# Gated linear attention and a mixture of experts: both loops written out on the four compute engines

## Chip, cores and metric

One core of one Trainium2 chip. The time is that of the device in microseconds, the median of several executions; lower is better.

## The reference

```python
# B = 16 sequences, T = 512 tokens, D = 128; H = 8 heads; E = 8 experts, top 4, and a shared one twice as wide
q = _l2norm((x @ Wq).reshape(B, T, H, D))
k = _l2norm((x @ Wk).reshape(B, T, H, D))
v = (x @ Wv).reshape(B, T, H, D)
alpha = sigmoid(x @ Wg).reshape(B, T, H, D)
def step(S, qkva):                          # over the T tokens
    q_t, k_t, v_t, a_t = qkva
    S = a_t[..., None] * S + k_t[..., None] * v_t[:, :, None, :]
    return S, einsum('bhkv,bhk->bhv', S, q_t)
x = _layernorm(x + scan(step, S0, (q, k, v, alpha)) @ Wo)

h = x @ lin0_w + lin0_b
h = _swiglu(h, swi1_w1, swi1_b1, swi1_w2, swi1_b2)      # silu(h @ w1 + b1) * (h @ w2 + b2)
topv, topi = top_k(softmax(h @ gate_w.T), 4)            # topv scaled to the sum 1
routed = sum over the chosen e of topv_e * (silu(h @ exp_w1[e]) * (h @ exp_w3[e])) @ exp_w2[e]
shared = silu(h @ sh_w1) * (h @ sh_w3) @ sh_w2
h = (routed + shared) @ lin1_w + lin1_b
h = _swiglu(h, swi2_w1, swi2_b1, swi2_w2, swi2_b2)
x = _layernorm(x + h)
```

## The kernel before

The attention stage takes the 16 batches one after the other, each in 4 slots, one for a pair of heads; the scan over tokens is worked out in chunks of 128 tokens by matmuls. A slot P works on the scores of pair P while the projections of pair P + 1 and the outputs of pair P - 1 are woven in between. The expert stage takes 16 tiles of 512 tokens, in pairs, and in each tile 8 experts and 2 halves of the shared one. Every engine has its own program; they meet at semaphores, each of which counts up over the whole run, so that a wait in a loop waits for a count worked out from the loop's index. On TensorE, ScalarE, VectorE and GpSimd the first and the last batch are written out, and batches 1 to 14 are one loop whose body is a whole batch; in the expert stage the first pair of tiles is written out (on all but GpSimd also the last), and the pairs between are a loop. SyncE, which issues the transfers, has loops of its own.

Of the kernel before, what the change touches and what calls it, by code (L numbers as in the profile page):

```python
# [5 lines left out]
def gated_linear_attention_and_moe_block(  # L6
# [56 lines left out]
    B, T, D = x.shape  # L63
# [22 lines left out]
    with ctx:  # L86
# [207 lines left out]
        def await_count(eng, s, count):  # L294

            if not (isinstance(count, int) and count <= 0):
                eng.wait_ge(s, count)
# [12 lines left out]
        def block_product(eng, ops, par, P, n):  # L310

            m = 2 ** n
            if n == 0:
                eng.wait_ge(pj_evac, P * 8 + 6)
            else:

                before, count = (tot_pool, P * 2 + n) if n <= 2 else (tot_done, P * 5 + n - 2)
                eng.wait_ge(before, count)
            src = tot(par, m).rearrange("p (n two) -> p n two", two=2)
            ops.tensor_tensor(tot(par, 2 * m), src[:, :, 0], src[:, :, 1], ALU.mult).then_inc(tot_pool if n < 2 else tot_done, 1)  # L320
# [18 lines left out]
        def slots(b, first, last):  # L339
            for p in range(NP):  # L340
                yield p, b * NP + p, not (first and p == 0), not (last and p == NP - 1)
# [102 lines left out]
        @block.gpsimd  # L444
        def _(pool):
            pool_setup(pool)
            for i in range(2):
                nc.gpsimd.memset(at_sb[i][:, :, :], 0.0).then_inc(at_zero, 1)

            def norms(par, P):  # L450

                await_count(pool, ss_full, P * 2)
                def low_square(n):
                    pool.wait_ge(sq_full, P * 4 + n + 1)
                    pool.wait_ge(sq_top, P * 4 + n + 1)
                    nc.gpsimd.tensor_tensor(sq_lo[:, n, :], sq_sb[:, n % 2, :], sq_hi[:, n, :], ALU.subtract).then_inc(sq_done, 1)  # L456

                def inverse_norms(i):

                    pool.wait_ge(ss_evac, P * 2 + i + 1)  # L460
                    nc.gpsimd.tensor_tensor(rn_sb[par][:, i, :, :].rearrange("p h c -> p (h c)"), ss_sb[:, i * G:(i + 1) * G],  # L461
                                            expo[:, 0:G], ALU.pow).then_inc(rn_done, 1)

                for n in range(2 * HP - 1):
                    low_square(n)
                inverse_norms(0)
                low_square(2 * HP - 1)

                await_count(pool, q1_done, (P - 1) * 3)
                await_count(pool, k_up, (P - 1) * 6)  # L470
                await_count(pool, q_up, (P - 1) * 6)
                await_count(pool, s_done, (P - 1) * HP * (NC - 1))
                block_product(pool, nc.gpsimd, par, P, 0)
                inverse_norms(1)
                block_product(pool, nc.gpsimd, par, P, 1)

            def ln_rstd(n):

                pool.wait_ge(ve_done, n + 1)
                nc.gpsimd.tensor_tensor(rstd[:, :], ve[:, :], expo[:, 0:NC], ALU.pow).then_inc(rstd_done, 1)  # L480

            def body(b, first=False, last=False):
                for p, P, has_prev, has_next in slots(b, first, last):
                    if has_next:
                        norms((p + 1) % 2, P + 1)
                    if p == 1 and not first:
                        ln_rstd(b - 1)

            norms(0, 0)
            body(0, first=True)  # L490
            with pool.Fori(1, B - 1) as b:
                body(b)
            body(B - 1, last=True)
            ln_rstd(B - 1)

            def low_gc(n, par, e):

                k = n * NE + e
                pool.wait_ge(a_gc, k + 1)
                nc.gpsimd.tensor_tensor(gc_part[1][(par * NE + e) % 4], gc[(par * NE + e) % 4], gc_part[0][(par * NE + e) % 4].bitcast(fp32), ALU.subtract).then_inc(p_gc, 1)  # L500

            def ffn(b, first=False):
                for par in range(2):
                    for e in range(NE):
                        low_gc(b + par, par, e)
                        if e == 4 and not (first and par == 0):
                            ln_rstd(B + b + par - 1)

            ffn(0, first=True)
            with pool.Fori(1, B // 2) as i:  # L510
                ffn(2 * i)
            ln_rstd(2 * B - 1)

# [2 lines left out]
        def _(pe):  # L516
# [268 lines left out]
                        transposes_of_x(b + 1)  # L785

            body(0, first=True)
            with pe.Fori(1, B - 1) as b:
                body(b)
            body(B - 1, last=True)  # L790
            P = B * NP - 1
# [81 lines left out]
            def ffn(b, first=False, last=False):  # L873
                for par in range(2):
                    n = b + par
                    has_prev = not (first and par == 0)
                    has_next = not (last and par == 1)
                    for e in range(NE):
                        up(n, par, e)

                        if e < LAG and has_prev:
                            down(n - 1, 1 - par, NE + e - LAG)
                        if e >= LAG:
                            down(n, par, e - LAG)
                        if e >= NS:
                            spread_weights(n, e)
                        if e == 0 and has_next:

                            pe.wait_ge(v_lg, n + 1)
                            head_x(n + 1)  # L890
                        if e == 1:
                            if has_next:

                                pe.wait_ge(a_x1T, n + 2)
                                pe.wait_ge(v_x1T, n + 2)
                            weights_t(n)
                        if e == 2:

                            pe.wait_ge(a_ct, n + 1)
                            if has_next:  # L900
                                head_z(n + 1)
                        if e == 3 and has_prev:
                            if has_next:

                                pe.wait_ge(v_xt32, n + 2)
                            tail_z(n - 1)
                        if e == 4 and has_prev:
                            tail_h(n - 1)
                        if e == 6 and has_next:
                            if has_prev:  # L910

                                pe.wait_ge(res_done, B + n)
                            head_gate(n + 1, 1 - par)
# [10 lines left out]
            pe.wait_ge(e_lo, 3)  # L924
            pe.wait_ge(const_dve, 5)
            ffn(0, first=True)
            with pe.Fori(1, B // 2 - 1) as i:
                ffn(2 * i)
            ffn(B - 2, last=True)
            for e in range(NE - LAG, NE):  # L930
# [6 lines left out]
        def _(act):  # L937
# [151 lines left out]
                        high_experts(p)  # L1089

            body(0, first=True)
            with act.Fori(1, B - 1) as b:
                body(b)
            body(B - 1, last=True)
            for h in range(HP):
# [52 lines left out]
            def ffn(b, first=False, last=False):  # L1148
                for par in range(2):
                    n = b + par  # L1150
                    has_prev = not (first and par == 0)
                    has_next = not (last and par == 1)
                    for e in range(NE):
                        silu_expert(n, e)

                        if e > 0:
                            high_gc(n, par, e - 1)
                        elif has_prev:
                            high_gc(n - 1, 1 - par, NE - 1)
                        if e == 0 and has_next:  # L1160
                            head_x(n + 1)
                        if e == 1:
                            take_weights_t(n)
                        if e == 2 and has_prev:
                            take_r(n - 1)
                        if e == 2 and has_next:
                            head_z(n + 1)
                        if e == 3 and has_next:
                            head_xt(n + 1, 1 - par)
                        if e == 3 and has_prev:  # L1170
                            tail_z(n - 1)
                        if e == 7 and has_next:
                            exp_logits(n + 1)
# [7 lines left out]
            head_xt(0, 0)  # L1181
            exp_logits(0)
            ffn(0, first=True)
            with act.Fori(1, B // 2 - 1) as i:
                ffn(2 * i)
            ffn(B - 2, last=True)
            high_gc(B - 1, 1, NE - 1)
# [5 lines left out]
        def _(dve):  # L1193
# [229 lines left out]
                        low_xT(b + 1)  # L1423

            body(0, first=True)
            with dve.Fori(1, B - 1) as b:
                body(b)
            body(B - 1, last=True)
            P = B * NP - 1
# [147 lines left out]
            rank_experts(0)  # L1577
            choose(0)
            ffn(0, first=True)
            with dve.Fori(1, B // 2 - 1) as i:  # L1580
                ffn(2 * i)
            ffn(B - 2, last=True)
            low_r(B - 1)
# [30 lines left out]
```

## Time and profile before

| | |
|---|---|
| time, median of 3 | 2013.74 us (2011.88 to 2014.73) |
| the profiled execution | 2015.12 us, span 2013.3 us, granted clock 0.96 |
| TensorE matmul busy | 1769.1 us (88%) |
| VectorE busy | 1595.3 us (79%) |
| ScalarE busy | 1194.5 us (59%) |
| GpSimd busy | 936.1 us (46%) |
| chain that ended last | PE 42%, issue 22%, DVE 18%, POOL 11%, ACT 5% |
| DMA queue of kind instruction | 256 packets, 4.19 MB, 0.9% of 16 engines' span |

PE is TensorE, PEld its weight loads, DVE VectorE, ACT ScalarE, POOL GpSimd. "issue" is time in which an engine waited for nothing that the profile shows. The granted clock is a share of full speed. L607, say, is line 607 of the kernel; L532 to L534 are the three passes of every projection, of attention and of experts. The attention stage fills about the first 1465 us, the expert stage the rest.

### The profile page before, as it was taken

The page shows a single profiled execution, that of the slowest core. Times are in us where ns is not written, and L with a number is a line of the kernel's source. Part 1 is how long each engine was busy: PE and PEld are TensorE (multiplying, and loading weights), DVE is VectorE, ACT ScalarE, POOL GpSimd, SP SyncE. Part 2 cuts the span into 40 slices and gives each one's busy share as a digit, 9 for nine tenths or more (in the row PEclk, how much of TensorE's full clock was granted, in tenths as well). Part 3 has the DMA queues.
Part 4 walks back from the last instruction along what each step waited for, and adds up shares of the span by engine and source line. Part 5 has one row for each costly group of instructions (what it writes and reads, how often), then busy time and mean ns, then how long its engine had stood idle before and what let it go on. Part 6 is the DMA issues. An engine that isn't in the chain of part 4 may idle for free.

```text
span 2013.3 us, 75320 instructions
## 1 busy us (share of the span) xinstructions
PE 1769.1 (88%) x29575; PEld 1411.6 (70%) x29575; DVE 1595.3 (79%) x3391; ACT 1194.5 (59%) x2608; POOL 936.1 (46%) x731
## 2 busy tenths in 40 slices
PE   6998888898888888888988888899879999999997
PEld 5777767777777777677777777677756666666664
DVE  6898779797878787797978787788957778787775
ACT  6766656565656566565656565566635555555553
POOL 6554445454545444454545454445514444444443
PEclk9999989899999999899999999999989999999998
DMA  7000000000000000000000000000000000000000
GB/s 195 8 3 9 3 8 3 8 2 8 8 3 8 3 8 3 8 3 8 2 8 8 3 8 3 8 3 8 3 12 11 11 21 21 10 21 10 21 16 11
DMA packets 28580, 26.13 MB, mean 13 GB/s; under 512 B 1928, under 2 KB 23696, under 8 KB 28304
## 3 DMA queue, kind: packets, MB, share of 16 engines
q1 hardware_dynamic: 28304, 21.77, 3.7%
q8 instruction: 256, 4.19, 0.9%
q14 instruction: 20, 0.16, 0.0%
HBM read 13.38 MB, written 4.19 MB: 9 GB/s over the span
## 4 chain that ended last, share of the span: by engine, by line
PE 42%; issue 22%; DVE 18%; POOL 11%; ACT 5%; DVEq 1%; POOLq 0%; DMA 0%; ACTq 0%; SPq 0%
DVE k_sb L1236 6%; PE bank L674 5%; PE bank L532 5%; PE bank L622 5%; POOL wq_lo L500 4%; POOL wk_lo L500 4%; PE bank L533 4%; PE bank L534 4%; PE bank L664 4%; PE bank L581 3%; PE bank L619 3%; DVE s_sb L1274 3%; PE bank L638 3%; DVE tot_sb L320 2%; PE bank L607 2%
## 5 line engine op out<-in xcount | busy, mean ns | idle before, releaser
L456 POOL TENSOR_TENSOR sq_lo<-sq_sb,sq_hi 128x512 bf16<-128x512 f32 x256 | 330.2, 1290 | 533.3 <-ACT sq_hi L962 532.1
L1236 DVE TENSOR_TENSOR qq_sb<-qq_sb,tot_sb 128x512 f32<-128x512 f32 (+1 forms) x384 | 257.7, 671 | 177.3 <-PE bank L619 173.6
L1236 DVE TENSOR_TENSOR k_sb<-k_sb,tot_sb 128x512 f32<-128x512 f32 (+1 forms) x384 | 379.3, 988 | 3.5 <-PE bank L622 2.2
L461 POOL TENSOR_TENSOR rn_sb<-ss_sb,expo 128x8 f32<-128x8 f32 x128 | 214.8, 1678 | 122.3 <-DVE ss_sb L1281 122.3
L1009 ACT ACTIVATE at_sb<-diag_sb 32x256 f32<-32x256 f32 x256 | 106.0, 414 | 202.7 <-DVE diag_sb L1248 198.0
L984 ACT ACTIVATE v_sb<-bank,rn_sb 128x128 f32<-128x128 f32 x512 | 139.0, 383 | 71.3 <-PE bank L534 68.1
L500 POOL TENSOR_TENSOR wq_lo<-v_sb,wq_hi 128x512 fp32r<-128x512 f32 x80 | 103.7, 1296 | 146.8 <-ACT wq_hi L1132 146.8
L500 POOL TENSOR_TENSOR wk_lo<-v_sb,wk_hi 128x512 fp32r<-128x512 f32 x80 | 104.2, 1302 | 134.0 <-ACT wk_hi L1132 134.0
L619 PEld LDWEIGHTS bank<-qq_sb,k_sb 128*32 128x32 f32 x12288 | 123.9, 110 | 58.7 <-issue 40.9
L664 PE MATMUL bank<-v_sb,at_sb 128*128 128x128 f32 x1024 | 147.5, 287 | 18.2 <-DVE res L1288 18.2
L619 PE MATMUL bank<-qq_sb,k_sb 128*32 128x16 f32 x12288 | 141.6, 185 | 20.8 <-DVE k_sb L1236 12.1
L674 PE MATMUL bank<-s_sb,qq_sb 128*128 128x128 f32 x768 | 115.7, 288 | 48.3 <-DVE s_sb L1274 48.3
L1125 ACT ACTIVATE sq_sb<-bank 128x512 f32<-128x512 f32 x160 | 95.6, 597 | 103.2 <-PE bank L534 101.6
L320 DVE TENSOR_TENSOR tot_sb<-tot_sb 128x128 f32<-128x128 f32 (+4 forms) x320 | 150.1, 469 | 4.4
L532 PE MATMUL bank<-wg_hi,ew_hi 128*128 128x512 f32 x320 | 140.3, 438 | 7.4 <-DVE v_sb L1525 6.7
L664 PEld LDWEIGHTS bank<-v_sb,at_sb 128*128 128x128 f32 x1024 | 124.4, 192 | 23.1 <-issue 19.0
L674 PEld LDWEIGHTS bank<-s_sb,qq_sb 128*128 128x128 f32 x768 | 97.1, 194 | 54.4 <-DVE s_sb L1274 54.3
L320 POOL TENSOR_TENSOR tot_sb<-a_sb 128x512 f32<-128x512 f32 x64 | 94.1, 1470 | 87.9 <-DVE s_sb L1274 84.5
L973 ACT ACTIVATE a_sb<-bank 128x512 f32<-128x512 f32 x128 | 70.3, 595 | 101.1 <-PE bank L534 99.1
L622 PE MATMUL bank<-qq_sb,k_sb 128*32 128x32 f32 (+1 forms) x3072 | 122.1, 212 | 8.1 <-issue 6.1
L622 PEld LDWEIGHTS bank<-qq_sb,k_sb 128*32 128x32 f32 (+1 forms) x3072 | 106.5, 126 | 30.8 <-issue 24.2
L533 PE MATMUL bank<-wg_lo,ew_hi 128*128 128x512 f32 x320 | 126.3, 395 | 0.0
(204 smaller groups left out, 4820.7 us busy)
## 6 DMA issues: line engine op xcount, KB each, us to landing
x_nat<-in_L_attn_x_dram SPq DMA_DIRECT2D x16, 256.0 KB, 3.8
x_nat<-x_all SPq DMA_DIRECT2D x16, 256.0 KB, 2.4
out_dram<-k_sb SPq DMA_DIRECT2D x16, 256.0 KB, 2.3
ew_raw<-in_L_ffn_exp_w_dram SPq DMA_DIRECT2D x3, 512.0 KB, 5.8
qq_sb<-in_L_attn_Wq_dram SPq DMA_DIRECT2D x1, 512.0 KB, 3.9
qq_sb<-in_L_attn_Wk_dram SPq DMA_DIRECT2D x1, 512.0 KB, 5.9
k_sb<-in_L_attn_Wg_dram SPq DMA_DIRECT2D x1, 512.0 KB, 6.7
k_sb<-in_L_attn_Wv_dram SPq DMA_DIRECT2D x1, 512.0 KB
```

The costliest lines, as they stand in the source:

```text
L320: ops.tensor_tensor(tot(par, 2 * m), src[:, :, 0], src[:, :, 1], ALU.mult).then_inc(tot_pool if n < 2 else tot_done, 1)
L456: nc.gpsimd.tensor_tensor(sq_lo[:, n, :], sq_sb[:, n % 2, :], sq_hi[:, n, :], ALU.subtract).then_inc(sq_done, 1)
L461: nc.gpsimd.tensor_tensor(rn_sb[par][:, i, :, :].rearrange("p h c -> p (h c)"), ss_sb[:, i * G:(i + 1) * G], expo[:, 0:G], ALU.pow).then_i ...
L500: nc.gpsimd.tensor_tensor(gc_part[1][(par * NE + e) % 4], gc[(par * NE + e) % 4], gc_part[0][(par * NE + e) % 4].bitcast(fp32), ALU.subtra ...
L532: nc.tensor.matmul(out_ap, stat(0), mov(0), start=start, stop=False)
L533: nc.tensor.matmul(out_ap, stat(0), mov(1), start=False, stop=False)
L619: mm = nc.tensor.matmul(out[n * SB:(n + 1) * SB, g * HB:(g + 1) * HB], k_sb[par][:, left:left + SB], halves(qd_sb[par][:, left:left + SB], ...
L622: mm = nc.tensor.matmul(out[2 * m * n:2 * m * n + m, g * m:(g + 1) * m], k_sb[par][:, left:left + m], qd_sb[par][:, left + m:left + 2 * m] ...
L664: nc.tensor.matmul(y_ps[:, c * D:(c + 1) * D], at_sb[par][:, h * NC + c, :], v_sb[par][:, c, h * D:(h + 1) * D], start=p == 0 and h == 0 a ...
L674: mm = nc.tensor.matmul(y_ps[:, c * D:(c + 1) * D], qd_sb[par][:, lo:lo + C], s_sb[:, h, c - 1, :], start=False, stop=p == NP - 1 and h == ...
L984: last = nc.scalar.activation(v_sb[par][:, c, h * D:(h + 1) * D], pj[n][:, at:at + D], ACT.Copy, scale=rn_sb[par][:, 1, h, c:c + 1])
L1236: return nc.vector.tensor_tensor(view, view, by, ALU.mult)
```

## The change

The `Fori` loops over batches 1 to 14 and over the pairs of tiles become Python loops on the four compute engines: the program holds every batch and every pair, and each wait has a constant count. The loops of SyncE stay.

```diff
@@ gpsimd
-            with pool.Fori(1, B - 1) as b:
+            for b in range(1, B - 1):
                 body(b)
...
-            with pool.Fori(1, B // 2) as i:
+            for i in range(1, B // 2):
                 ffn(2 * i)
@@ tensor
-            with pe.Fori(1, B - 1) as b:
+            for b in range(1, B - 1):
                 body(b)
...
-            with pe.Fori(1, B // 2 - 1) as i:
+            for i in range(1, B // 2 - 1):
                 ffn(2 * i)
@@ scalar
-            with act.Fori(1, B - 1) as b:
+            for b in range(1, B - 1):
                 body(b)
...
-            with act.Fori(1, B // 2 - 1) as i:
+            for i in range(1, B // 2 - 1):
                 ffn(2 * i)
@@ vector
-            with dve.Fori(1, B - 1) as b:
+            for b in range(1, B - 1):
                 body(b)
...
-            with dve.Fori(1, B // 2 - 1) as i:
+            for i in range(1, B // 2 - 1):
                 ffn(2 * i)
```

## Rows read from the trace of the kernel before

**Rows 1.** Busy us by window: first slots of batches 1, 2, 14 and 15.
```profile
core 0: us, PE busy (x) PEld busy (x) DVE busy (x) ACT busy (x) POOL busy (x), PEclk, DMA share, GB/s
112.59:132.26 19.67, 18.92 (x430) 15.83 (x428) 17.14 (x36) 13.82 (x35) 9.82 (x8) 1.00 0.01 2
196.89:223.48 26.59, 21.39 (x430) 18.06 (x428) 17.34 (x36) 13.96 (x34) 10.25 (x8) 0.87 0.01 3
1302.82:1329.71 26.89, 21.25 (x430) 17.97 (x428) 17.35 (x36) 13.96 (x34) 10.05 (x8) 0.87 0.01 3
1395.51:1415.03 19.52, 18.90 (x430) 15.90 (x428) 17.20 (x36) 13.76 (x34) 10.67 (x8) 1.00 0.01 3
```

**Rows 2.** Waits of PE, 28 to 1465 us: total us, times, longest.
```profile
PE bank L532 <- issue: 36.1, 14, 3.0
...
PE bank L607 <- issue: 20.0, 13, 1.9
```

**Rows 3.** The same waits of PE in the expert stage, 1485 to 1960 us.
```profile
PE bank L826 <- issue: 4.2, 14, 0.3
...
PE bank L532 <- issue: 0.2, 1, 0.2
```

## The prediction

> TensorE sets the pace: it is busy in 88% of the span, and in a slot (one pair of heads of one batch) it idles little, but for the first slot of most batches of the middle. There it comes out of the loop's branch. Each of the 13 returns (batches 2 to 14) leaves it idle with nothing that the trace shows to wait for: 36.1 us over 14 gaps ahead of the first projection, and 20.0 us over 13 gaps in the scores right behind, 56 us together [rows 2].
>
> The slots bear it out. The first slot behind a return takes 26.59 and 26.89 us; the same slot takes 19.67 us where the loop is entered from straight code, and 19.52 us in the last batch, which is straight code already [rows 1]. All hold 430 matmuls. So a return costs 26.74 - 19.60 = 7.1 us: about 4.3 us of gaps, and the rest because the granted clock is 0.87 in that slot instead of 1.00 (its matmuls are busy 21.39 instead of 18.92 us) and because the other engines start late [rows 1, 2]. The change makes each of these slots a straight one: 13 x 7.1 = 93 us. The other slots follow waits on VectorE and GpSimd that stay.
>
> In the expert stage a return shows nothing: the only gap by issue ahead of L532 is 0.2 us, and the 14 of 0.3 us at L826 come once per tile, inside the body [rows 3]. I take nothing for it. No data, tile or order of work changes, and constants in place of counts worked out from the loop's index can only shorten the issue. Sum: 2013.7 - 93 = 1921 us.
>
> [...]
## The result and the profile after

The kernel takes 1902.1 us (median of 4, 1900.64 to 1904.32) against 2013.26 us; the ratio is 0.9449, 95% interval 0.9432 to 0.9465. That is 111 us less. The profiled executions have spans of 1898.9 and 2013.3 us, 114.4 us apart, and the sums below are made between these two.

The same windows of the kernel after: first slots of batches 1, 2, 14 and 15 (they answer to [rows 1]), the third slot of batch 2, batches 2 to 14 together, and 13 tiles of the expert stage, from the transposes of x (L804) for the third tile to those for the last. Columns as in [rows 1].

```profile
111.31:130.85 19.54, 18.76 (x430) 15.81 (x428) 17.39 (x36) 13.85 (x35) 10.66 (x8) 1.00 0.01 3
195.29:214.81 19.52, 18.74 (x430) 15.80 (x429) 17.35 (x36) 13.84 (x35) 10.69 (x8) 1.00 0.02 3
1201.50:1221.03 19.53, 18.75 (x430) 15.80 (x428) 17.41 (x36) 13.84 (x35) 10.69 (x8) 1.00 0.01 3
1287.03:1306.56 19.53, 18.75 (x430) 15.80 (x428) 17.39 (x36) 13.85 (x35) 10.69 (x8) 1.00 0.01 3
236.54:257.42 20.88, 18.84 (x430) 15.80 (x428) 19.05 (x41) 13.53 (x34) 10.46 (x8) 1.00 0.01 4
195.29:1287.03 1091.74, 992.86 (x22311) 836.15 (x22309) 962.73 (x2042) 729.84 (x1731) 569.35 (x429) 0.99 0.02 6
1416.86:1824.12 407.26, 393.12 (x1691) 273.17 (x1690) 319.64 (x703) 230.71 (x377) 181.85 (x143) 1.00 0.06 18
```

The kernel before in the windows that answer to the last three of these:

```profile
245.34:267.63 22.29, 20.27 (x431) 16.95 (x429) 20.21 (x42) 13.47 (x33) 10.70 (x8) 0.92 0.01 2
196.89:1395.51 1198.62, 1037.33 (x22310) 871.76 (x22308) 967.52 (x2042) 728.13 (x1730) 566.93 (x429) 0.94 0.02 6
1525.06:1936.69 411.63, 393.26 (x1691) 273.36 (x1690) 321.96 (x703) 230.71 (x377) 182.15 (x143) 1.00 0.05 17
```

Batches 2 to 14 give 1198.62 - 1091.74 = 106.9 us of the 114.4, and these rows split them in two. TensorE's idle time falls from 1198.62 - 1037.33 = 161.3 to 1091.74 - 992.86 = 98.9 us, by 62.4. Its busy time for the same 22,310 matmuls falls by 44.5 us, and that is clock: 0.94 granted before, 0.99 after. By slots, the 13 first ones fall from 344.3 to 254.2 us (90.1), the 13 third ones from 290.7 to 276.3 us (14.4), the others by 2.4. The expert stage's windows differ by 4.4 us, and the ends of the kernel by the remaining 3.

The waits of PE in the kernel after, 28 to 1375 us (they answer to [rows 2]), with three that have nothing to do with the loop:

```profile
PE bank L674 <- DVE s_sb L1274: 38.4, 45, 1.4
PE bank L571 <- POOL sq_lo L456: 30.6, 63, 1.0
PE bank L664 <- DVE res L1288: 17.5, 15, 1.2
...
PE bank L532 <- issue: 5.9, 15, 0.5
```

The gaps of 2.5 to 3.0 us ahead of L532 are gone: the 15 that are left stand in other slots and are 0.5 us at most. No gap by issue ahead of L607 is left. In the expert stage the waits are (they answer to [rows 3]):

```profile
PE bank L849 <- DVE v_sb L1525: 5.9, 14, 0.4
PE bank L532 <- DVE v_sb L1525: 5.7, 14, 0.4
PE bank L826 <- issue: 3.6, 14, 0.3
```

Where before had them at:

```profile
PE bank L849 <- DVE v_sb L1525: 8.9, 14, 0.8
PE bank L532 <- DVE v_sb L1525: 5.8, 14, 0.5
PE bank L826 <- issue: 4.2, 14, 0.3
```

### The profile page after: what moved, and what is told of

Read it like the earlier page. It is cut to its first block, busy times and chain, and to the rows that moved or that the text cites. A ratio compares the mean times of both kernels' runs of the same rounds, so it can differ in the third digit from the quotient of the medians.

```text
span 1898.9 us, 70377 instructions
## 1 busy us (share of the span) xinstructions
PE 1721.5 (91%) x29575; PEld 1374.2 (72%) x29575; DVE 1586.7 (84%) x3391; ACT 1196.6 (63%) x2608; POOL 938.3 (49%) x731
## 4 chain that ended last, share of the span: by engine, by line
PE 55%; DVE 23%; issue 10%; ACT 9%; POOL 3%; DMA 0%; DVEq 0%; POOLq 0%; ACTq 0%; SPq 0%
PE bank L532 8%; PE bank L534 7%; PE bank L533 7%; PE bank L674 5%; DVE k_sb L1236 5%; PE bank L622 5%; PE bank L664 5%; PE bank L581 3%; PE bank L619 3%; POOL sq_lo L456 3%; PE bank L607 2%; PE bank L638 2%; DVE s_sb L1274 2%; PE bank L571 2%; DVE tot_sb L320 2%
## 5 line engine op out<-in xcount | busy, mean ns | idle before, releaser
L1236 DVE TENSOR_TENSOR k_sb<-k_sb,tot_sb 128x512 f32<-128x512 f32 (+1 forms) x384 | 383.5, 999 | 3.1 <-PE bank L622 3.0
L461 POOL TENSOR_TENSOR rn_sb<-ss_sb,expo 128x8 f32<-128x8 f32 x128 | 220.8, 1725 | 107.8 <-DVE ss_sb L1281 107.8
L532 PE MATMUL bank<-wg_hi,ew_hi 128*128 128x512 f32 x320 | 140.4, 439 | 6.6 <-DVE v_sb L1525 6.6
L973 ACT ACTIVATE a_sb<-bank 128x512 f32<-128x512 f32 x128 | 76.4, 598 | 98.0 <-PE bank L534 91.8
```

The source lines that it names most:

```text
L532: nc.tensor.matmul(out_ap, stat(0), mov(0), start=start, stop=False)
L1236: return nc.vector.tensor_tensor(view, view, by, ALU.mult)
```

## The experiments

All four are the kernel before with one thing altered (the last four rows of the table), and ran on one chip beside runs of the kernel before (2013.35 us, 7 runs).

| what is altered | us | ratio (95%) | 13 first slots | 13 third slots | third slots over 22 us |
|---|---|---|---|---|---|
| nothing (before) | 2013.35 | | 344.3 | 290.7 | 13 |
| all four engines written out (the change) | 1902.1 | 0.9449 (0.9432 to 0.9465) | 254.2 | 276.3 | 3 |
| TensorE alone written out | 1910.48 | 0.9487 (0.9468 to 0.9506) | 252.7 | 279.5 | 5 |
| the other three alone | 1990.09 | 0.9890 (0.9870 to 0.9909) | 332.5 | 281.5 | 7 |
| a hint ahead of TensorE's branch | 1937.75 | 0.9623 (0.9604 to 0.9642) | 273.0 | 277.1 | 3 |
| loops of one trip | 1902.89 | 0.9448 (0.9427 to 0.9469) | 254.7 | 274.6 | 2 |

Slots are in us, summed over batches 2 to 14, read from the start of one L595 group to the next.

### TensorE alone

```diff
-            with pe.Fori(1, B - 1) as b:
+            for b in range(1, B - 1):
                 body(b)
...
-            with pe.Fori(1, B // 2 - 1) as i:
+            for i in range(1, B // 2 - 1):
                 ffn(2 * i)
```

> Only TensorE's two loops are written out; GpSimd, ScalarE and VectorE keep theirs. Theory A (the returns of TensorE's own loop are the cost): the 13 first slots fall from 26.5 us to about 19.6, the clock stops falling behind them, and the kernel takes 1905 to 1920 us, what is left over 1902 being the other engines' returns and counts. Rival (every engine's return holds the slot up, TensorE's only shows it): the first slots stay above 23 us, since VectorE comes late too, and the kernel takes 1950 to 1980 us.

1910.48 us: theory A. Its windows, the first slot of batch 2 and batches 2 to 14:

```profile
198.10:217.52 19.42, 18.90 (x430) 15.80 (x428) 17.17 (x36) 13.72 (x34) 10.31 (x8) 1.00 0.01 3
198.10:1295.81 1097.71, 996.36 (x22310) 836.37 (x22309) 966.00 (x2042) 725.74 (x1730) 565.57 (x429) 0.99 0.02 6
```

TensorE's loops alone carry 102.9 of the 111 us. The other engines still return over their whole bodies, and the first slot is as short as in the change: their returns do not lie on its path.

### The other three alone

```diff
-            with pool.Fori(1, B - 1) as b:      # and act, dve; also their loops over pairs
+            for b in range(1, B - 1):
                 body(b)
```

> The other part alone: GpSimd, ScalarE and VectorE written out, TensorE keeps both loops. Theory A: the 13 gaps of 2.5 to 3.0 us ahead of the first projection and of 1.2 to 1.9 us in the scores stay, first slots stay at 26 to 27 us, and the kernel takes 2005 to 2014 us, the expert stage perhaps 4 us shorter. Rival (every engine's return counts): first slots of 22 to 24 us and 1950 to 1980 us.

1990.09 us, 23 us less than before, where theory A said at most 8 and the rival 33 to 63. The waits of PE, 28 to 1460 us:

```profile
PE bank L532 <- issue: 35.3, 15, 3.0
PE bank L607 <- issue: 15.3, 13, 1.8
```

Both gaps of a return are there, as theory A has it, but the second is only 0.2 to 0.8 us in 4 of the 13. What I had not expected is that 7 of the 13 first slots take only 24.4 to 25.1 us, the rest 26.3 to 26.8, and that 6 third slots drop to 20.8 to 21.0. Three of the first slots, those of batches 2, 3 and 6:

```profile
198.20:224.46 26.26, 21.46 (x431) 18.13 (x429) 17.25 (x36) 14.09 (x35) 9.70 (x8) 0.87 0.01 4
288.60:313.35 24.75, 21.29 (x430) 17.85 (x428) 16.24 (x36) 14.08 (x35) 10.53 (x8) 0.86 0.01 3
559.81:584.25 24.44, 20.09 (x430) 17.03 (x428) 17.11 (x36) 13.96 (x35) 10.83 (x8) 0.93 0.01 3
```

The short slots are of two kinds. In three of them, as in the last line, the clock is 0.93 instead of 0.87 and TensorE is 1.4 us less busy. In the other four, as in the middle line, the clock is as low as before, and it is the second gap that is short: 0.71 us there, against 1.3 to 1.8 us in the slots of 26.3 us and more. Why either happens is not shown. In total the first slots give 11.8 us, the third ones 9.2. Its expert tiles average 31.32 us (31.33 in the change, 31.66 before), against 31.67 us with TensorE alone written out: the expert stage's gain belongs to the other engines' loops.

### A hint ahead of the branch

```diff
-            with pe.Fori(1, B - 1) as b:
+            with nc.Fori(1, B - 1, engines=[mybir.EngineType.PE], hint_back_edge=True) as b:
                 body(b)
```

```profile
PE bank L607 <- issue: 18.0, 14, 3.0
PE bank L622 <- issue: 10.1, 31, 0.7
PE bank L619 <- issue: 6.6, 16, 0.9
PE bank L532 <- issue: 0.5, 1, 0.5
```

With the same branch, the same loop and the same counts, the gap ahead of L532 (36.1 us before) is gone: the first projection starts 0.36 us into each first slot, instead of 2.9 to 3.5 us behind a return before. The second gap, in the scores behind it, is still there, 0.8 to 1.5 us in batches 2 to 14; that both gaps would shrink to under 1 us held for the first alone. The granted clock is 1.00 in all 13 first slots. The last batch tests the theory from the other side: there the hint says "back" and the loop ends. Its first slot (the third line; above it those of batches 2 and 6):

```profile
199.46:220.95 21.49, 19.20 (x431) 16.07 (x429) 16.99 (x36) 13.74 (x34) 9.81 (x8) 1.00 0.01 3
545.72:566.34 20.62, 18.97 (x431) 15.92 (x429) 17.30 (x36) 13.74 (x34) 9.82 (x8) 1.00 0.01 3
1319.53:1343.09 23.56, 19.95 (x430) 16.98 (x428) 17.21 (x36) 13.83 (x34) 10.85 (x8) 0.93 0.01 3
```

and the gap in it:

```profile
1324.38 0.48 PE L607 MATMUL bank<-qq_sb,k_sb 128*32 128x32 f32 x17 [2.98 <-issue]
```

23.56 us, where the same slot takes 19.52 us in the kernel before, which leaves its loop without a hint. The way that was not announced is the one that stalls. Of the 27 us that this kernel stays over the one with TensorE alone written out, 20.3 lie in the 13 first slots and 4 in that of the last batch.

### Loops of one trip

```diff
-            with pe.Fori(1, B - 1) as b:        # all four engines, both loops
-                body(b)
+            for t in range(1, B - 1):
+                with pe.Fori(t, t + 1) as b:
+                    body(b)
```

> All batches and pairs stand in the program one behind the other, but each inside a loop of a single trip, on all four engines: the loop's counter, the counts worked out from it and its branches stay, only the jump back over a whole body is gone. Theory A1 (far returns cost): first slots of about 19.6 us, 1902 to 1912 us, the expert stage's tiles still at 31.7 us if counts from registers are what sets them apart from the 31.33 us of the written-out ones. Rival A2 (counts and branches): first slots stay over 24 us and the kernel takes 1990 to 2015 us.

1902.89 us, the time of the change. Each engine still passes the compare-and-branch at the end of 20 loops (21 on GpSimd) and keeps their counters, but never goes back. The counts in the waits did not stay, though: with a known index they become constants (the trace has 20 ALU_OP register instructions on TensorE instead of 1438). So the run says that branches that do not go back are free here, and nothing of counts from registers. Its expert tiles take 31.33 us, not the 31.7 named as one outcome, which fits the counts being gone.

## Why the direction was right and the size too small

**The main cause.** It is TensorE's jump back over its own attention body. With TensorE alone written out the kernel takes 1910.5 us, 102.9 of the 111.2 us gained. Each of the 13 returns left TensorE idle for 2.5 to 3.0 us ahead of the first projection and, after some 54 small matmuls, for 1.2 to 1.9 us more; together 56 us with no semaphore to wait for (0.46 us of it is a gap in the first batch, which is no return's). After the change none of these gaps is left. The other three engines' loops, written out alone, give 23 us.

**Why it stands still: right, and shown.** The prediction took the gap for the return's, not for the batch's, since the two first slots that are reached without a return took 19.6 us instead of 26.7. What the return waits for is code that is not at hand. The trace of the kernel before shows it being brought, in packets of 16 KB on the DMA queue q8, kind instruction. In each of the 13 slots behind a return one starts 0.4 us into the slot (0.9 us in batch 14) and takes 0.9 to 1.4 us, and the first projection starts 1.6 to 1.7 us behind its end; in batch 2 the packet starts at 197.28 us and the projection at 199.84 us. In the first slots of batches 1 and 15, reached without a return, the first projection starts 0.36 us into the slot, and the packets that start 2.6 and 4.1 us into it leave no such gap. The number of packets on q8 goes with TensorE's loops: 256 before and with the other three engines written out, 236 with TensorE written out, alone or with the others, 244 with the hint. With branch, loop and counts all kept and only a hint ahead of the branch that it will go back, the gap ahead of the first projection fell from 36.1 us in total to 0.5 us (the one in the first batch) and the kernel to 1937.8 us; there the first projection of each slot starts before any q8 packet of that slot does, so its code was at hand when TensorE came back. In the last batch, where that hint was wrong, the first slot took 23.56 instead of 19.52 us with a gap of 2.98 us, which ends 1.45 us behind the end of a packet that starts 2.2 us into the slot. The branch itself is not the price: with every batch and pair in a loop of a single trip, whose branch never goes back, the kernel took 1902.9 us. Nor is it the price of every jump back. In the kernel before, TensorE's loop in the expert stage has a body of some 260 matmuls, against 1716 in the attention stage, and its five returns left it idle for 0.13 to 0.17 us each. The first of them, between these two lines:

```profile
1617.20 0.39 PE L849 MATMUL bank<-comb_t,spread 24*128 24x512 bf16 x1
1617.76 0.47 PE L532 MATMUL bank<-wg_hi,ew_hi 128*128 128x512 f32 x1 [0.17 <-issue]
```

No packet of q8 starts between 1606 and 1951 us of that trace, where all five of these returns lie; the code of the short body stayed at hand.

The second gap of a long return, in the scores, goes with a second packet: it starts 3.4 to 3.9 us into the slot, and the matmul behind the gap starts 1.3 to 1.6 us behind its end (1.2 to 1.6 us with the hint, where the packet starts 0.4 to 1.2 us into the slot). Why that packet starts no earlier no run here shows. By length of body it is 2.5 to 3.0 us at the first gap behind the long one, at most 0.17 us behind the short one, and no such gap where every batch lies in sequence.

**The return's price: right.** It was put at 7.1 us for each of 13, 93 us in all. The 13 first slots fell from 344.3 to 254.2 us, by 90.1, or 6.9 each.

**"The other slots follow waits on VectorE and GpSimd that stay": wrong, 16.8 us, of which 14.4 in the third slots.** This is the step that failed: it priced the clock in the first slot of each batch only. Each third slot of a batch took 22.3 to 22.4 us before at a granted clock of 0.92, and mostly 20.9 us at 1.00 after. All of it is clock: TensorE's busy time in the 13 third slots falls from 264.0 to 249.9 us, its idle time stays at 26.7 and 26.4. The kernel before had signs both ways. In batch 1, which no return precedes, the third slot took 20.95 us (first line below; the same slot of batch 2 took 22.29 us at 0.92). In the last batch, reached without a return too, it took 22.25 us at the low clock (second line). So the term could have been seen, but not its size:

```profile
154.13:175.08 20.95, 18.93 (x431) 15.79 (x429) 19.08 (x41) 13.52 (x33) 10.51 (x8) 1.00 0.01 2
1436.77:1459.02 22.25, 20.19 (x431) 16.97 (x429) 20.07 (x42) 13.56 (x34) 10.86 (x8) 0.92 0.01 2
```

The waits of TensorE in the third slots of batches 1 and 2 of the kernel before:

```profile
165.93 0.73 PE L619 MATMUL bank<-qq_sb,k_sb 128*32 128x16 f32 x64 [0.30 <-DVE k_sb L1236]
168.02 0.94 PE L674 MATMUL bank<-s_sb,qq_sb 128*128 128x128 f32 x6 [1.37 <-DVE s_sb L1274]
...
257.12 0.73 PE L619 MATMUL bank<-qq_sb,k_sb 128*32 128x16 f32 x64 [0.29 <-DVE k_sb L1236]
259.22 0.94 PE L674 MATMUL bank<-s_sb,qq_sb 128*128 128x128 f32 x6 [1.37 <-DVE s_sb L1274]
```

The waits named did stay, and they are alike to 0.01 us. What differs is that in the second of the two the granted clock falls from 1.00 to 0.50 behind them (from 260.2 to 263.5 us); in the first it stays at 1.00. It does so in all 13 third slots before, in 7 with the return gaps kept and the other engines written out, and in 2 to 5 of 13 in the four kernels whose first gap is closed. So with the returns' gaps gone there are fewer of these falls. A return just ahead is not needed for one, as the last batch shows, and why one slot is hit and its twin is not stays open.

**The expert stage at nothing: 4.4 us too little.** That its returns cost TensorE next to nothing was right (there are five, not the six of the prediction), and that written-out code there would bring new gaps, the strongest rival (2040 us), did not come about. But a tile took 31.66 us on average and takes 31.33 us. The wait for VectorE ahead of the weights' spread (L849) fell from 8.9 to 5.9 us in total, from 0.8 to 0.4 us at its longest. With TensorE alone written out the tiles stayed at 31.67 us, with only the other three they took 31.32. So it is theirs. Both tiles of a pair gain, 0.4 and 0.3 us, and not only the one behind a return; so it is probably the counts that these engines work out from the loop's index ahead of their waits (1454 ALU_OP register instructions on VectorE before and none after, 1196 on ScalarE, 595 on GpSimd), which no run here isolates.

**The sum.** 90.1 (first slots) + 14.4 (third slots) + 2.4 (other slots) + 4.4 (experts) + 3 (the ends) = 114 us between the profiled executions, 111 between the medians. The prediction's 93 had the first term alone, and 1902.1 us fell 4 us under its lower bound of 1906.

**The gap and the clock.** Over batches 2 to 14 TensorE is idle 62.4 us less and busy 44.5 us less for the same matmuls. Two fifths of the gain there are not idle time but half speed, 32.2 us of it in the first slots, right behind the gap, and 14.1 in the third: behind a return, from 202 to 209 us of the kernel before, the granted clock is 0.51, and there a pass of 512 columns took 0.63 us instead of 0.40.

```profile
202.00:209.00 7.00, 5.95 (x54) 4.96 (x58) 1.85 (x4) 4.45 (x9) 2.15 (x2) 0.51 0.01 2
260.00:264.00 4.00, 4.00 (x63) 3.61 (x61) 3.80 (x9) 2.23 (x6) 2.49 (x3) 0.57 0.00 0
```

These rows are windows of the kernel before; the second is the fall in the third slot. With the hint, where a gap of 0.8 to 1.5 us remains behind each return, the clock stayed at 1.00 in all 13 first slots; in the last batch, with its gap of 2.98 us, it was 0.93.

## What to carry to other kernels

Here each jump back over a body of 1716 matmuls and as many weight loads cost 6.9 us on the engine that sets the pace, and one over 260 matmuls 0.17 us at most. Look for a gap marked "issue" ahead of the first instruction of the body, once per trip, and compare with a trip that is reached without a jump. If the program may grow, write the loop out on that engine first (here 103 of 111 us); if it may not, a hint ahead of the branch gave back 76 us here. When a gap on TensorE is priced, read the granted clock of every slot of the period against a period without the gap, not only of the slot that holds it.

## What the runs showed that was not expected

- The return stalls twice: 2.5 to 3.0 us at the target and 1.2 to 1.9 us some 54 matmuls on. The hint closes the first and leaves 0.8 to 1.5 us of the second.
- TensorE's clock fell twice per batch before, right behind the return and again some 60 us on, in the third slot, and only a handful of times in the whole stage after.
- The two halves of the change gain 102.9 and 23.3 us alone, 126 in sum, and 111 together. What the other engines' loops gain with TensorE's gaps in place, shorter first slots and fewer falls in the third, lies where closing these gaps gains too.
- Written-out loops on the other three engines make an expert tile 0.34 us shorter while the busy time of every engine stays within 1%. The counts are the probable cause, which is not shown.
